# Attention: the product of probabilities and values made for both heads of a pair at once, in the even step

## What was changed

The product `mix` is made once for both heads, in the even step: two heads by two query tiles fill a bank, query tiles 0 and 1 in `mixed` (half 0), 2 and 3 in `outp` (half 1). It is 18 matmuls, six groups of three. The odd step has no product any more. The transposed probabilities get room for both heads (`pt_hi`, `pt_lo`), for which `raw_v` and `raw_o` move onto the memory of the raw query and key weights, and the loads are ordered accordingly. ScalarE and VectorE take out each half instead of each head.

```diff
-        raw_v = m.sb("raw_v", [P, 2, KL])
-        raw_o = m.sb("raw_o", [P, 2, D])
+        raw_v = m.at("raw_v", [P, 2, KL], F32, g.raw_at)
+        raw_o = m.at("raw_o", [P, 2, D], F32, g.raw_at + 2 * KL * 4)
...
-        pt_hi = m.sb("pt_hi", [P, sum(SEEN)], F32R)
-        pt_lo = m.sb("pt_lo", [P, sum(SEEN)], F32R)
+        pt_hi = m.sb("pt_hi", [P, 2, sum(SEEN)], F32R)
+        pt_lo = m.sb("pt_lo", [P, 2, sum(SEEN)], F32R)
...
-        def pt_at(x, k):
+        def pt_at(x, h, k):
 
             at = sum(S - i * P for i in range(k))
-            return x[:, at:at + S - k * P]
+            return x[:, h, at:at + S - k * P]
+
+        HALVES = (mixed, outp)
+        MIX = ((0, 0, 1), (1, 0, 1), (0, 1, 2), (1, 1, 2), (1, 3, 2), (1, 2, 3))
+
+        def half_of(half):
+
+            return HALVES[half][:].rearrange("p (h n) -> p h n", h=2)
+
+        def mix_rows(half, k):
+
+            first = max(2 * half, k)
+            at = sum(S - i * P for i in range(k)) + (first - k) * P
+            return slice(at, at + (2 * half + 2 - first) * P), slice((first - 2 * half) * P, 2 * P)
+
+        def mix_at(x, half):
+
+            return x[:, :, 2 * half * P:(2 * half + 2) * P]
...
-            load_outputs(0)
-            with sp.Fori(1, NP) as p:
-                sp.wait_ge(wq_ready, 2 * p)
-                sp.wait_ge(wr_ready, p)
-                load_queries(sp, g, io, p)
-                sp.wait_ge(wo_ready, 2 * p)
+            for p in range(NP):
+                sp.wait_ge(wq_ready, 2 * p + 2)
+                sp.wait_ge(wr_ready, p + 1)
                 load_outputs(p)
+                if p + 1 < NP:
+                    sp.wait_ge(wo_ready, 2 * p + 2)
+                    load_queries(sp, g, io, p + 1)
...
-            def mix(j, s, n_out):
-
-                b = s // 2
-                past(pe, mix_ready, j)
-                if n_out is not None:
-                    pe.wait_ge(out_added, n_out)
-                for i, (k, ready) in enumerate(((0, 1), (1, 2), (3, 2), (2, 3))):
+            def mix(n, b, j):
+
+                past(pe, out_added, QB * n)
+                for i, (half, k, ready) in enumerate(MIX):
                     pe.wait_ge(turn_lo, 3 * j + ready)
-                    t = b * QB + k
-                    last = split_matmul(nc, mixed[:, k * P:S], g.val_hi[:, t, :], g.val_lo[:, t, :],
-                                        pt_at(pt_hi, k), pt_at(pt_lo, k), i == 0, i == QB - 1)
-                last.then_inc(mix_mm, 1)
+                    rows, cols = mix_rows(half, k)
+                    tile = b * QB + k
+                    last = split_matmul(nc, half_of(half)[:, :, cols], g.val_hi[:, tile, :], g.val_lo[:, tile, :],
+                                        pt_hi[:, :, rows], pt_lo[:, :, rows], k == 0, k == (2 if half else 1))
+                    if k == (2 if half else 1):
+                        last.then_inc(mix_mm, 1)
 

...
                         if back:
                             turn(j - 1, (s - 1) % NS, (2,), NG * (j + 1))
-                            mix(j - 1, (s - 1) % NS, None)
+                            mix(B * p + s // 2 - 1, (s // 2 - 1) % B, j - 1)
                         rest = 1
...
                         if len(uses) > rest and uses[rest][1] == "query":
                             front_one(*uses[rest])
                             rest += 1
-                        mix(j - 1, s - 1, QB * (n + 1) if out else None)
                     for i in range(rest, len(uses)):
...
-            def mix(j, h):
-                act.wait_ge(mix_mm, j + 1)
-                nc.scalar.activation(mix_hi[:, h, :], mixed[:], ACT.Copy).then_inc(mix_hi_ready, 1)
+            def mix(n):
+                for half in range(2):
+                    act.wait_ge(mix_mm, 2 * n + half + 1)
+                    nc.scalar.activation(mix_at(mix_hi, half), half_of(half), ACT.Copy).then_inc(mix_hi_ready, 1)
...
-                    if back:
-                        mix(j - 1, (s - 1) % 2)
+                    if back and s % 2 == 0:
+                        mix(B * p + s // 2 - 1)

...
-            def mix(j, h):
-                dve.wait_ge(mix_hi_ready, j + 1)
-                nc.vector.tensor_tensor(mix_lo[:, h, :], mixed[:], mix_hi[:, h, :].bitcast(F32),
-                                        ALU.subtract).then_inc(mix_ready, 1)
+            def mix(n):
+                for half in range(2):
+                    dve.wait_ge(mix_hi_ready, 2 * n + half + 1)
+                    nc.vector.tensor_tensor(mix_at(mix_lo, half), half_of(half), mix_at(mix_hi, half).bitcast(F32),
+                                            ALU.subtract).then_inc(mix_ready, 1)
 

...
                         if back:
-                            turn(j - 1, (0, 1))
-                        if back:
-                            turn(j - 1, (2,))
+                            turn(j - 1, 1, (0, 1, 2))
                         use(("query",))
                         normalise(j, 0)
                         if back:
-                            mix(j - 1, 1)
+                            mix(B * p + s // 2 - 1)
                     else:
                         n, b = B * p + s // 2 - 1, (s // 2 - 1) % B
                         out = not (first and s == 1)
                         use(("rope",))
-                        turn(j - 1, (0, 1))
+                        turn(j - 1, 0, (0, 1))
                         if out:
                             add(n, b, (0, 1), last and s > 1)
-                        turn(j - 1, (2,))
+                        turn(j - 1, 0, (2,))
                         if out:
                             add(n, b, (2, 3), last and s > 1)
                         normalise(j, 1)
                         use(("query",))
-                        mix(j - 1, 0)
```

More of the change, by code:

```diff
@@ L762, in _ @@
             turn(j, NS - 1, (0, 1, 3, 2), NG * (j + 1))
-            mix(j, NS - 1, QB * (B * NP - 1))
+            mix(B * NP - 1, B - 1, j)
             project(B * NP - 1, range(QB))
@@ L788, in softmax, with turn @@
                     last.then_inc(exp_done, 1)
-            def turn(j, parts):
+            def turn(j, h, parts):
                 for i in parts:
@@ L793, in turn @@
                     for k in ((0,), (1, 3), (2,))[i]:
-                        last = nc.scalar.activation(pt_at(pt_hi, k), turned_at(k), ACT.Copy)
+                        last = nc.scalar.activation(pt_at(pt_hi, h, k), turned_at(k), ACT.Copy)
                     last.then_inc(turn_hi, 1)
-            def mix(j, h):
-                act.wait_ge(mix_mm, j + 1)
-                nc.scalar.activation(mix_hi[:, h, :], mixed[:], ACT.Copy).then_inc(mix_hi_ready, 1)
+            def mix(n):
+                for half in range(2):
+                    act.wait_ge(mix_mm, 2 * n + half + 1)
+                    nc.scalar.activation(mix_at(mix_hi, half), half_of(half), ACT.Copy).then_inc(mix_hi_ready, 1)
             def pair(p, first, last):
@@ L808, in pair @@
                     if back:
-                        turn(j - 1, (0, 1, 2))
+                        turn(j - 1, (s - 1) % 2, (0, 1, 2))
                     for i, (kind, a) in enumerate(uses):
@@ L819, in _ @@
             over_pairs(act, pair)
-            turn(NS * NP - 1, (0, 1, 2))
-            mix(NS * NP - 1, 1)
+            turn(NS * NP - 1, 1, (0, 1, 2))
+            mix(B * NP - 1)
         @block.vector
@@ L876, in turn @@
                     for k in ((0,), (1, 3), (2,))[i]:
-                        last = nc.vector.tensor_tensor(pt_at(pt_lo, k), turned_at(k),
-                                                       pt_at(pt_hi, k).bitcast(F32), ALU.subtract)
+                        last = nc.vector.tensor_tensor(pt_at(pt_lo, h, k), turned_at(k),
+                                                       pt_at(pt_hi, h, k).bitcast(F32), ALU.subtract)
                     last.then_inc(turn_lo, 1)
-            def mix(j, h):
-                dve.wait_ge(mix_hi_ready, j + 1)
-                nc.vector.tensor_tensor(mix_lo[:, h, :], mixed[:], mix_hi[:, h, :].bitcast(F32),
-                                        ALU.subtract).then_inc(mix_ready, 1)
+            def mix(n):
[3 more added lines that the diff above has]
+                                            ALU.subtract).then_inc(mix_ready, 1)
             def add(n, b, tiles, complete=False):
@@ L2496, in build @@
             g.q_gain = a.sb("q_gain", [P, KQ])
+            g.raw_at = (nc.sbuf_base + 31) // 32 * 32
             g.raw_q = a.sb("raw_q", [P, 2, QL])
```

## What the kernel has to compute

```python
kv = rmsnorm(ckv, kv_a_ln_w) @ kv_b_w.T
kv = kv.reshape(B, S, H, NOPE + VD).transpose(0, 2, 1, 3)
k_nope, v = (kv[..., :NOPE], kv[..., NOPE:])
...
scores = jnp.einsum('bhqd,bhkd->bhqk', query, key_s) * SCALE
scores = jnp.where(causal[None, None], scores, -jnp.inf)
probs = jax.nn.softmax(scores.astype(jnp.float32), axis=-1)
attn = jnp.einsum('bhqk,bhkd->bhqd', probs, v)
attn = attn.transpose(0, 2, 1, 3).reshape(B, S, H * VD)
return attn @ o_w.T
```

## Baseline

| | |
|---|---|
| median of 3 runs | 2102.68 us (2101.21 to 2104.87) |
| the profiled execution | 2103.57 us, span 2101.7 us |
| busy, share of the span | PE 95%, PEld 79%, DVE 63%, ACT 38%, POOL 32% |

### One profiled run, no edit

The page is one execution under the profiler, slowest core; times in us unless marked ns, Lnnn a source line. Parts: engine busy times, 40 slices in busy tenths (PEclk is TensorE's granted clock), DMA queues, the critical chain, the costliest instruction groups (busy, mean ns, idle before and its releaser), DMA issues.

```text
span 2101.7 us, 27440 instructions
## 1 busy us (share of the span) xinstructions
PE 1999.5 (95%) x9824; PEld 1650.5 (79%) x9824; DVE 1334.3 (63%) x2831; ACT 804.8 (38%) x1748; POOL 675.4 (32%) x550
## 2 busy tenths in 40 slices
PE   8799999999999999966799999999999999999997
PEld 6688888888888888854588787778877788888886
DVE  5677777777777777778763445534367745555456
ACT  5444444444444444435333132313323433333332
POOL 1122222111111111102331133123304576667772
PEclk9899999999999999987899999999999999999999
DMA  6000000000000000030211222021202011111101
GB/s 213 27 13 15 13 14 12 14 12 14 12 14 12 14 12 1 1 121 0 91 43 38 81 70 71 11 70 60 71 21 80 18 43 41 61 61 60 61 21 40
DMA packets 63962, 86.61 MB, mean 41 GB/s; under 512 B 16128, under 2 KB 28288, under 8 KB 63872
## 3 DMA queue, kind: packets, MB, share of 16 engines
q1 hardware_dynamic: 50560, 82.27, 11.4%
q10 hardware_dynamic: 13312, 3.15, 0.8%
HBM read 78.07 MB, written 4.19 MB: 39 GB/s over the span
## 4 chain that ended last, share of the span: by engine, by line
PE 43%; DVE 6%; ACT 1%; ACTq 1%; issue 1%; DMA 0%; DVEq 0%
PE ring_bank L91 12%; PE ring_bank L92 12%; PE ring_bank L93 12%; PE side_bank L93 2%; PE side_bank L91 2%; PE side_bank L92 2%; ACTq L1873 1%; DVE ring_bank L2229 1%; ACT h_hi L1921 1%; DVE h_lo L2231 1%; DVE late_amax L2053 1%; PE side_bank L1607 0%; DVE res L1003 0%; DMA late_quantised_t<-late_quantised_rows 0%; PE side_bank L1659 0%
## 5 line engine op out<-in xcount | busy, mean ns | idle before, releaser
L951 POOL TENSOR_TENSOR qrot_swapped<-qrot_swapped,sin 128x512 f32<-128x512 f32 x31 | 40.2, 1298 | 580.0 <-DVE qrot_swapped L844 580.0
L91 PE MATMUL ring_bank<-hi_down,h_hi 128*128 128x512 f32 x512 | 203.3, 397 | 11.8 <-DVE h_lo L2231 11.8
L2265 DVE SCALAR_TENSOR_TENSOR res<-ring_bank,weight,res 128x512 f32<-128x512 f32 x128 | 92.3, 748 | 186.2 <-PE ring_bank L93 186.1
L93 PE MATMUL ring_bank<-hi_down,h_lo 128*128 128x512 f32 x512 | 201.6, 394 | 0.0
L786 ACT ACTIVATE probs<-score_bank,neg_max 128x512 f32<-128x512 f32 (+3 forms) x256 | 132.7, 526 | 173.2 <-DVE neg_max L861 173.2
L2394 POOL TENSOR_TENSOR lo_gate<-raw_gate,hi_gate 128x512 fp32r<-128x512 f32 x36 | 47.0, 1304 | 391.2 <-ACT hi_gate L1834 389.2
L91 PE MATMUL ring_bank<-xt_hi,hi_gate 128*128 128x512 f32 x372 | 150.1, 404 | 1.4 <-DVE xt_lo L2149 1.4
L2229 DVE TENSOR_TENSOR ring_bank<-ring_bank,silu 128x512 f32<-128x512 f32 x72 | 50.1, 696 | 157.1 <-ACT silu L1919 156.9
L92 PE MATMUL ring_bank<-xt_lo,hi_gate 128*128 128x512 f32 x372 | 146.3, 393 | 0.0
L93 PE MATMUL ring_bank<-xt_hi,lo_gate 128*128 128x512 f32 x372 | 146.2, 393 | 0.0
L1919 ACT ACTIVATE silu<-ring_bank 128x512 f32<-128x512 f32 x72 | 43.0, 598 | 242.1 <-PE ring_bank L93 224.2
(11 more groups left out here) (464 smaller groups left out, 5768.8 us busy)
## 6 DMA issues: line engine op xcount, KB each, us to landing
raw_gate<-in_w_g SPq DMA_DIRECT2D x16, 1024.0 KB, 5.2
raw_up<-in_w_u SPq DMA_DIRECT2D x16, 1024.0 KB, 7.6
raw_down<-in_w_d SPq DMA_DIRECT2D x16, 1024.0 KB, 5.2
res<-in_x SPq DMA_DIRECT2D x4, 1024.0 KB, 8.8
raw_o<-in_w_o_t SPq DMA_DIRECT2D x8, 512.0 KB, 4.0
out_y<-res SPq DMA_DIRECT2D x8, 512.0 KB, 2.9
x_t<-in_x_t SPq DMA_DIRECT2D x3, 1024.0 KB, 5.8
raw_q<-in_wq_nope SPq DMA_DIRECT2D x8, 384.0 KB, 3.2
```

The costliest lines, as they stand in the source:

```text
L91: nc.tensor.matmul(out, w_hi, x_hi, start=start, stop=False)
L93: return nc.tensor.matmul(out, w_lo, x_hi, start=False, stop=stop)
L951: nc.gpsimd.tensor_tensor(rot_swapped[:], rot_swapped[:], g.sin[:], ALU.mult).then_inc(rope_swapped, 1)
L2265: nc.vector.scalar_tensor_tensor(row, down[t][:], weight[:, u * QB + t, e:e + 1], row, ALU.mult, ALU.add).then_inc(down_added, 1)
```

## Measured

New time over old: 1.0217, so slower.

The kernel takes 2150.53 us after the change (2145.88 to 2151.5), against 2102.84 us before it: a ratio of 1.0217, 95% interval 1.0204 to 1.0229, 2.2% slower.

What follows compares the result with a forecast made beforehand. The prediction took TensorE as the attention's limit, busy for 396.11 of 400 us. It summed +48 us of waits in the odd steps and -14 us from the joint product to +34 us, 2137 us, range 2121 to 2150.

Steps and rivals of the forecast that it cites:

- The hole: Behind the next query's matmuls, TensorE stands about 1.5 us for the query's low part in 31 odd steps: +48 us.
- The joint product: Product for both heads in 18 matmuls, 3.4 us instead of 3.84 us: saves about 0.45 us a pair of steps, 14 us.
- The way to the other side: Odd step: relieved VectorE and ScalarE finish the query at once, TensorE idles under 0.4 us; 2096 us; chance of faster 0.04.

## Afterwards

### Why the prediction was right in its direction and 14 us short in its size

The kernel became 2.2% slower, 2150.5 us against 2102.8 us; 2137 us had been forecast, with 2150 us as the upper bound, which the median passes by 0.5 us. The cause is a hole in TensorE's stream, in each odd step behind the matmuls of the next query. ScalarE copies their bank only when the last of them is done (0.60 us) and VectorE then subtracts (0.69 us), and until this low part is there TensorE can neither start the next scores nor use the bank. Before the change one head's product ran in just that time; the change moved it to the even step and left nothing in its place.

- **The hole, forecast as 1.5 us in 31 odd steps, 48 us.** The mechanism was right, and the size nearly: the trace has 48.3 us of waits for the query's low part (2.5 us before), 1.58 us more than before in an ordinary odd step and 52.0 us in all from the query's first matmul to the next work. Three steps were longer than the one that was read: the first odd step, where ScalarE's copies of the rotary part, held up by GpSimd, come ahead of the query's (a wait of 3.05 us), and two in the last pair, where VectorE also takes the statistics of the finished rows before it comes to the query (1.90 us each). One step of the steady state stood for all of them. With six useless matmuls put into every hole, 43 us of work, the kernel did not get slower but took 2142.5 us; and the kernel before, with 11 of the 12 matmuls of the odd step's product left out, won 5 us of some 56 us. Both show that this time belongs to the wait.
- **The joint product, forecast to save 14 us.** It saved 11.6 us, and 1.2 us of these are a wait that stood in the first pair's product before. An ordinary pair of products took 1.92 + 2.01 = 3.93 us before and takes 3.61 us now, 0.32 us less where 0.45 us had been forecast. Both sides were sized too low: 3.84 us for two heads was twice the odd step's product, while the even step's, behind the transposes, is longer; and the joint one, put at 3.4 us, was worked out with 0.22 to 0.23 us for a matmul of 512 columns, where they start 0.23 to 0.24 us apart and the first one behind the transposes takes 0.32 us. The Trainium skill ("TensorE: Matmul & The Clock Gate", section "Wait — 56ns, not 53.3ns?") gives 215.7 ns from start to start at full clock for 512 columns; in this trace it is more, and the trace decides.
- **The clock, not in the sum, and the step that failed.** The forecast priced the holes by their length alone and put nothing on what follows them. Behind the longest waits the granted clock fell to the lower of its two levels (1.2 instead of 2.4 GHz) for a while: it was 0.62, 0.68 and 0.67 on the mean of windows of 9.0, 5.3 and 5.2 us at waits of 3.05, 1.90 and 1.90 us, and the scores in them took 6.06, 5.27 and 5.24 us instead of 3.7 us. It was 0.65 at the end of the attention. Kept busy with useless matmuls, TensorE stayed at a granted clock of 1.00 in these places, and the kernel took 2142.5 us, 8 us less: 5.6 us in the three steps and 2.6 us at the end. That is the largest part of the 13.5 us by which the forecast was short. In the slow stretch at the end matmuls of 512 columns start 0.43 us apart (951.34 to 951.77); the same section of the Trainium skill gives 426.7 ns for the lower clock, and the trace agrees.
- **The end of the attention, not in the sum.** Behind the last output tiles of step 63 a head's product had stood too. Now TensorE waits 3.36 us there for VectorE's normalised probabilities. The end of the attention takes 17.5 us instead of 13.3 us; with the clock kept up by useless matmuls it took 14.9 us, so 2.6 of these 4.2 us are the clock's.
- **The way to the other side, relieved copies that close the hole by themselves.** It did not happen: the query's copy starts 0.04 us after the recorded end of the last matmul, so there was nothing to gain ahead of it, and the two copies alone take 1.3 us. The hole closes only if something else stands in it. With the query's matmuls and VectorE's low part moved ahead of the last two output tiles the kernel took 2110.4 us. The normalisation, now late, held up the low part of the transposed probabilities, and with it the product in 16 of the 31 even steps, 11.5 us in all. With the normalisation moved into VectorE's gap as well it took 2093.0 us, 0.5% faster than before the change, with the joint product unchanged. So with the joint product in place, the order of the other work decides over 57.5 us (2150.5 - 2093.0). What the new order would do to the kernel before the change was not tried, so how much of the gain of some 10 us is the joint product's is not shown. The trace speaks for it in part: the products take 111.8 us instead of 123.2 us, but the attention as a whole is only 7.3 us shorter.

The parts: +52.0 for the holes, -11.6 for the product, +5.6 for the clock in the steps, +4.2 at the end, -1.2 for the rest make the attention 49.0 us longer; the span grew by 2149.1 - 2101.7 = 47.4 us. Against the forecast of +34 us that is 4 us more for the holes, 2.4 us less saved, 5.6 and 4.2 us that stood in no term, and -2.8 us spread.

### What to carry to other kernels

On an engine that is busy all the time, ask of each block that you move what wait it was covering: the timeline shows it as the copies of other engines that run beside it and end just before it does. What a block costs is then not its own length but how much it exceeds that wait, and moving it pays only together with something that takes its place. The Trainium skill ("Perfetto Trace Analysis", section "Optimization Strategy") advises to look for gaps on the limiting engine and for the semaphore that ends them; in the trace of before there was none to be found at this place, and the 1.5 us chain lay hidden under the product. When a reordering closes a gap, look at the in-order queue of the engine behind it too, since the first reordering here moved 11 us of waiting from one tile to another.

### What the runs showed of the hardware that was not expected

Waits far shorter than the stretches they spoiled cost twice: behind an idle time of 1.90 us the granted clock was 0.68 on the mean of the following 5.3 us, and the scores in it took 5.27 us instead of 3.69 us. In the ordinary odd steps of the same run, with 1.41 to 1.49 us of idle time each, no such fall was seen: from 130 to 880 us the granted clock was 1.00. In both of the reordered kernels one long score stretch was left in the first pair of heads (4.88 and 6.09 us), behind a wait of 3.06 and 3.05 us.
